# Preparing each token tile of a fused double-linear kernel one mask quarter earlier

### What does this kernel compute?

```python
def _layernorm(x, axis=-1, eps=1e-5):
    m = jnp.mean(x, axis=axis, keepdims=True)
    v = jnp.var(x, axis=axis, keepdims=True)
    return (x - m) / jnp.sqrt(v + eps)

def attn(data, weight, mask):          # weight, mask: 4096 x 4096
    block_mask = mask.reshape(128, 32, 128, 32).astype(jnp.float32).sum(axis=(1, 3)) > 0
    elem_mask = jnp.repeat(jnp.repeat(block_mask, 32, axis=0), 32, axis=1)
    return jnp.einsum('bsk,nk->bsn', data, weight * elem_mask)

def ffn(x, weight, bias):              # forward: only the sign of the weight counts
    return jnp.einsum('bsi,oi->bso', x, jnp.sign(weight)) + bias

x = data                               # 2 x 8192 x 4096, float32
x = x + _layernorm(attn(_layernorm(x), w1, mask))
x = x + _layernorm(ffn(_layernorm(x), w2, bias))
```

### What was edited?

The load of x tile 0 moves ahead of the first mask pieces, and every further load, and the statistics, of tile j+1 move to where tile j's stood in the loop over the mask quarters. TensorE transposes tile 0 in quarter 0 behind the mask bits, and tile j+1 at the end of quarter j, behind the products of that quarter; tile 4 comes behind the products of quarter 3 instead of amid them. GpSimd works out the scales of tiles 5 and 6 each directly ahead of that tile's normalisation, and the scale of tile 7 ahead of tile 6's; before, it was that of tile 5 ahead of tile 4's, and so on. ScalarE's program is the same.

```diff
--- before.py
+++ after.py
@@ -383,14 +383,16 @@
                 s.dma_start(xhalf(k, h), x_d[k * 128:(k + 1) * 128, h * 2048:(h + 1) * 2048]
                             ).then_inc(sem["ldX%d" % k], 16)
 
+            load_x(0, 0)
+            load_x(0, 1)
             for j in range(4):
                 for g in range(4 * j, 4 * j + 4):
                     load_mask(g)
-                load_x(j, 0)
-                load_x(j, 1)
+                load_x(j + 1, 0)
+                load_x(j + 1, 1)
                 for p in range(4 * j, 4 * j + 4):
                     load_w1(p)
-            for k in range(4, 8):
+            for k in range(5, 8):
                 load_x(k, 0)
                 load_x(k, 1)
             load_x(8, 0)
@@ -494,18 +496,18 @@
                 t.matmul(pb[:, 7 * 512 + 128:7 * 512 + 256], SEL[:, :],
                          BTD[:, j * 128:(j + 1) * 128], start=True, stop=True
                          ).then_inc(sem["msk_mm"], 1)
-                start_transposes(j, range(4))
+                if j == 0:
+                    start_transposes(0, range(4))
                 t.wait_ge(sem["tev"], 4 * j + 4)
                 for b in range(2 * j):
                     visit(j, j, b, b == 0, False)
-                if j == 3:
-                    start_transposes(4, range(4))
                 for b in (2 * j, 2 * j + 1):
                     wait_block_ready(t, b)
                     for k in range(j + 1):
                         ins = visit(k, k, b, b == 0, b == 7)
                         if b == 7:
                             ins.then_inc(sem["mm"], 1)
+                start_transposes(j + 1, range(4))
             for k in range(4, 16):
                 t.wait_ge(sem["tev"], 4 * k + 4)
                 t.wait_ge(sem["ev1"], k - 3)
@@ -684,12 +686,13 @@
                 v.bn_stats(BNST[:, c:c + 6], YS[:, i * 512:(i + 1) * 512]).then_inc(sem["bns"], 1)
 
 
+            x_stats(0)
             for j in range(4):
                 for g in range(4 * j, 4 * j + 4):
                     mask_piece(g)
                 v.wait_ge(sem["msk_mm"], 2 * j + 1)
                 mask_bits(7, j, 1)
-                x_stats(j)
+                x_stats(j + 1)
                 v.wait_ge(sem["msk_mm"], 2 * j + 2)
                 v.tensor_copy(ME[:, j * 128:(j + 1) * 128], pb[:, 7 * 512 + 128:7 * 512 + 256]
                               ).then_inc(sem["rdy_me"], 1)
@@ -698,7 +701,7 @@
                     v.wait_ge(sem["msk_rd"], 16)
                 for p in range(4 * j, 4 * j + 4):
                     weight_piece(p)
-            for k in range(4, 16):
+            for k in range(5, 16):
                 x_stats(k)
                 if k >= 8:
                     mask_piece(2 * k)
@@ -1021,9 +1024,9 @@
                                 ).then_inc(sem["stO%d" % (k % 3)], 16)
 
             for k in range(16):
-                if k < 5:
+                if k < 7:
                     x_scale(k)
-                if 4 <= k < 15:
+                if 6 <= k < 15:
                     x_scale(k + 1)
                 norm1(k)
                 if k == 10:
```

### What does the profiler show before the change?

The page is one execution under the profiler, slowest core; times in us unless marked ns, Lnnn a source line. Parts: engine busy times, 40 slices in busy tenths (PEclk is TensorE's granted clock), DMA queues, the critical chain, the costliest instruction groups (busy, mean ns, idle before and its releaser), DMA issues.

```text
span 1972.5 us, 26135 instructions; the slowest of 8 cores (1960.3 to 1972.5 us)
## 1 busy us (share of the span) xinstructions
PE 1858.3 (94%) x9483; PEld 876.1 (44%) x9483; DVE 966.7 (49%) x1441; ACT 483.9 (25%) x449; POOL 230.0 (12%) x420
## 2 busy tenths in 40 slices
PE   1469999999999999999999999999999999999996
PEld 1235544444444444444444444444444444444442
DVE  4586487856554441365562544334452243342465
ACT  1236600000000000033246444344321011110032
POOL 2334300000001110110110000000001011000110
PEclk9579999999999999999999999999999999999998
DMA  9978688967799874477879988998872655552474
GB/s 296 287 245 269 207 270 272 318 216 240 252 287 303 256 232 142 159 260 251 266 242 277 302 276 289 300 292 274 269 243 84 215 213 214 198 198 70 134 281 166
DMA packets 121791, 471.53 MB, mean 239 GB/s; under 512 B 13600, under 2 KB 13616, under 8 KB 106304
## 3 DMA queue, kind: packets, MB, share of 16 engines
q1 hardware_dynamic: 85248, 289.44, 46.9%
q0 software_dynamic: 36416, 180.41, 25.3%
HBM read 354.46 MB, written 115.34 MB: 238 GB/s over the span
## 4 chain that ended last, share of the span: by engine, by line
PE 91%; DVE 2%; POOL 2%; DMA 2%; ACT 2%; issue 1%; DVEq 0%; SPq 0%; POOLq 0%; ACTq 0%
PE pb L472 88%; PE pb L462 2%; DVE BNX L668 1%; DMA HT<-x 1%; ACT HT L834 1%; ACT HT L881 1%; POOL NTG L962 1%; POOL HT L971 1%; DMA ST<-x 0%; PE pb L454 0%; DMA RING<-x 0%; POOL NTG L961 0%; POOL RS L958 0%; DVEq L185 0%; POOL RS L963 0%
## 5 line engine op out<-in xcount | busy, mean ns | idle before, releaser
L472 PE MATMUL pb<-RING,HT 128*128 128x512 bf16 (+1 forms) x8192 | 1784.9, 380 | 6.8 <-ACT HT L834 5.4
L472 PEld LDWEIGHTS pb<-RING,HT 128*128 128x128 bf16 x8192 | 799.8, 98 | 970.1 <-issue 21.9
L757 DVE TENSOR_TENSOR YS<-pb,RR 128x512 bf16<-128x512 f32 x112 | 77.3, 692 | 338.0 <-PE pb L472 337.9
L684 DVE BATCH_NORM_STATS2 BNST<-YS 128x6 f32<-128x512 bf16 x240 | 150.3, 681 | 151.8 <-ACT YS L844 150.6
L844 ACT ACTIVATE YS<-pb 128x512 bf16<-128x512 f32 x128 | 74.7, 600 | 545.5 <-PE pb L472 545.2
L660 DVE TENSOR_TENSOR RING<-ST,ME 128x1024 bf16<-128x1024 f32 x122 | 145.3, 1221 | 102.7 <-PE pb L472 70.5
L850 ACT ACTIVATE RING<-ST 128x1024 fp8e4<-128x1024 f32 x128 | 132.0, 1067 | 174.5 <-DMA ST<-w2s 169.9
L636 DVE TENSOR_REDUCE RR<-ST 128x32 f32<-128x1024 int32 x120 | 142.7, 1211 | 35.8 <-DMA ST<-mask 34.5
L873 ACT ACTIVATE ST<-HT,NM,RS 128x2048 f32<-128x2048 bf16 x32 | 65.5, 2087 | 382.3 <-DVE NM L628 380.5
L834 ACT ACTIVATE HT<-pb 128x1024 bf16<-128x1024 bf16 x128 | 122.3, 1041 | 132.0 <-PE pb L462 132.0
L462 PE MATMUL pb<-IDN,HT 128*128 128x128 bf16 x1024 | 73.0, 233 | 71.1 <-ACT HT L881 62.5
(11 more groups left out here) (53 smaller groups left out, 349.4 us busy)
## 6 DMA issues: line engine op xcount, KB each, us to landing
ST<-w2s SPq DMA_DIRECT2D x128, 512.0 KB, 12.8
ST<-w1s SPq DMA_DIRECT2D x122, 512.0 KB, 10.6
ST<-mask SPq DMA_DIRECT2D x120, 512.0 KB, 9.3
ST<-x POOLq DMA_DIRECT2D x64, 512.0 KB, 10.6
out<-ST POOLq DMA_DIRECT2D x32, 1024.0 KB, 5.5
HT<-x SPq DMA_DIRECT2D x24, 1024.0 KB, 19.0
y1d<-YS POOLq DMA_DIRECT2D x32, 512.0 KB, 4.0
c1d<-RING POOLq DMA_DIRECT2D x32, 512.0 KB, 9.4
```

Source lines behind the costliest of these rows:

```text
L472: ins = t.matmul(bank(b), HT[:, c:c + 128], w[:, e * 512:(e + 1) * 512], start=(first and e == 0), stop=(last and e == 3))
L684: v.bn_stats(BNST[:, c:c + 6], YS[:, i * 512:(i + 1) * 512]).then_inc(sem["bns"], 1)
L757: v.tensor_tensor(YS[:, i * 512:(i + 1) * 512], bank(i), BIA[:, (slab % 2) * 512:(slab % 2) * 512 + 512], op=OP.add).then_inc(sem["ev2"], 1)
```

### How long did it take before?

| | us |
|---|---|
| median of 3 runs | 1977.79 |
| fastest run | 1975.43 |
| profiled execution, its own time | 1974.07 |
| profiled execution, span of the slowest core (core 5) | 1972.5 |
| TensorE matmuls busy in it | 1858.3 (94%) |
| VectorE busy | 966.7 (49%) |
| ScalarE busy | 483.9 (25%) |
| GpSimd busy | 230.0 (12%) |
| DMA queues of all kinds, mean 239 GB/s | 471.53 MB |

### What happened to the run time?

Run time went down by 1.4%.

| | before | after |
|---|---|---|
| median of 5 runs, us | 1977.79 | 1950.22 |
| fastest run, us | 1975.21 | 1947.96 |
| slowest core of the profiled execution (core 5), us | 1972.5 | 1948.7 |
| granted clock of core 5, mean | 0.978 | 0.985 |

The ratio of the times is 0.9864, 95% interval 0.9847 to 0.9881: 1.4% faster, about 27 us; the spans of the two profiled executions differ by 23.8 us. In one of the five runs on each side a whole die was slowed, and such runs are left out of every ratio. TensorE's matmuls are busy 1859.5 us after and 1858.3 before, so the gain is idle time.

A forecast was written before the change was run, and what follows sets the result against it. Until 145 us a serial lap, run four times, was taken to bound the kernel, with TensorE waiting 62.5 us for normalisation. Unit 2 about 19 us earlier, kept to the end, gave 1977.8 less 19: 1959 us, range 1951 to 1970.

The forecast's parts named there:

- The laps: Opening's mask quarters: about 5 + 7.5 + 2.1 + 5.5 + 1 = 21 us each, against 28 and 33 before.
- the last lap: Third to fourth mask sums, 68 to 93 us: about 25 us, since 24 products must follow the weights.
- The stretch from the fourth sums to tile 4's first products: Statistics and masking 10 us, 32 products 7 to 14, tile 4's transposes 5.5; products resume near 119 us instead of 142.
- tile 5's normalisation behind it: After tile 4's transposes: tile 5's normalisation stands behind these evictions and gives back about 3 us.
- Nothing later gives it back.: From unit 2's products (252.24 us before) to the end: they start about 19 us earlier and that lead is kept.
- The rival with the longer queue: Queue ahead of each weight quarter and loads of tiles 8 to 15 absorb the lead; time stays 1975 us; no separate chance.

### Why the prediction had the mechanism right and the gain too small

The kernel went from 1977.79 to 1950.22 us, ratio 0.9864 (0.9847 to 0.9881). The forecast was 1959 us, with 1951 to 1970 as its range: faster by 19 us, where 27 were measured, 0.8 us outside the range.

**The main cause of the gain.** Before, each mask quarter of the opening was one serial chain: mask sums on TensorE, statistics of a tile on VectorE, scale on GpSimd, normalisation on ScalarE, transposes, products, next mask sums. TensorE waited for the normalisation four times, 62.5 us in all. With x loaded and its statistics taken one tile ahead, that wait is 6.7 us, while the first sums come 10.2 us later and the products wait 18.0 us for masked weights. The distance between mask sums (a lap) falls from 28 and 33 us to 19.9 and 18.9, and unit 2, the first work behind the opening's 16 tiles, starts its products 25.9 us earlier (226.35 against 252.24 on core 5). After that point the remaining span is 1720.3 us before and 1722.3 after, so the lead reaches the end nearly whole.

**Which part does it.** Two parts: the early loads and the early statistics. The early loads alone gave a ratio of 1.0020 (1.0009 to 1.0031). The whole change without the early loads gave 1.0015 (0.9997 to 1.0033). The two together, with nothing else, gave 0.9896 (0.9874 to 0.9917). The statistics moved all by themselves were not run. TensorE's new order, which the prediction counted among the parts that shorten the lap, can be put back at no cost: 0.9864 (0.9848 to 0.9880). GpSimd's can too: 0.9862 (0.9844 to 0.9879). With both of these in their old places, tile 4's transposes wait 8.00 us amid the last quarter, and unit 2 starts 4.4 us later as a mean over six cores, which is the likely source of the 6 us between 0.9896 and 0.9864. So it is not the place of the transposes that breaks the chain. With TensorE's old order and early statistics, tiles 1 to 3 had their normalisation done when TensorE got to them: their transposes started without a wait for it.

**The laps, the step that failed.** The prediction priced a shortened lap as the sum of what was left of the engines' chain: statistics 5, scale 7.5, normalisation 2.1, transposes 5.5 and 1 more, about 21 us, and about 25 us for the last lap, where 24 products stand behind the masked weights. It so put the second, third and fourth sums at 46, 68 and 93 us; they came at 44.80, 64.65 and 83.55. The laps were 19.9 and 18.9 us where 22 and 25 were forecast, and that is 8.2 of the 11.4 us by which tile 5 came ahead of its forecast (113.61 against 125).

The last lap was mis-sized most, by 6 us. The prediction does not print its parts, but its 10 us for statistics and masking and 5.5 for transposes leave about 10 us for the 24 products, which is its price at the low clock (14 us for 32). They took 7.03 us. A faster clock after the change is not the reason: before it, groups of 24 products had taken 6.66 us (from 65.52) and 7.18 us (from 125.91) already. Only at the pace at which 8 products took 3.54 us (from 40.96) is 10 us right; 20 took 4.48 us where the granted clock was 1.00. The transposes took 2.98 us (80.63 to 83.61) instead of 5.5, because the sums behind them do not wait for the last eviction, as products do (1.33 us before), and because 16 of them took 1.06 us instead of 1.87, which is the 2.4 GHz level in place of the 1.2 GHz one. The granted clock of the stretch at 60 to 80 us is 0.91, where it was 0.67 before, but it is lower than before at 20 to 40 us (0.85 against 1.00).

The stretch from the fourth sums to tile 4's first products, forecast at 26 us, was nearly right (24.8), and so was tile 5's normalisation behind it. At the third group of tile 5's transposes the lead was 31.6 us and not 20.

Products as a whole did not get cheaper: the 132 products up to the first of tile 4 took 36.9 us before and 38.2 after. The transposes took about 15 us instead of 18. Of the 31.6 us of lead at tile 5, close to 30 are idle time and not clock.

**"Nothing later gives it back."** The prediction let the lead reach the end whole, and this was wrong by 5.7 us. Between tile 5 and unit 2 TensorE waits 5.6 us for GpSimd's normalisation of tiles whose x has only just arrived; the DMA share at 160 to 180 us went from 0.53 to 0.99. With 7 MB of mask transfers left out there (the second slab's masks are then wrong), the wait vanished, the same stretch took 105.8 us instead of 112.7, and one run took 1942.17 us. The prediction had named this as the way to no gain and had seen that the transfers allow the pace "but not much more", but charged nothing for it. The two errors have opposite signs: 11.4 us too little lead at tile 5 and 5.7 us given back and not foreseen. It is luck that they cancel in part, so that 19 us at unit 2 were forecast and 25.9 measured.

**The rival with the longer queue.** The prediction's way to no gain was that the longer queue ahead of each weight quarter, and the loads of tiles 8 to 15, absorb the lead. It was right that the transfers would become the limit, and wrong that they would take the lead away. 6 MB per lap at 327 GB/s is 19.2 us, against laps of 18.9 to 20.5 us, and the DMA share of the changed kernel is 0.98 to 1.01 from 20 to 120 us. With TensorE's order put back the transposes are out of the lap, TensorE waits in it, VectorE waits 2.6 to 2.9 us for x, and the lap is still 19.4 us. In the changed kernel the chain of statistics, masking, products and transposes fills the last lap too, so the two limits lie close together. By these numbers further reordering of the engine programs would hardly shorten the laps; that was not tried, and no run took transfers out of them.

**What stays open.** Whether the 5.6 us behind tile 8 are bandwidth alone, or the ring of load, statistics, scale and normalisation through the released buffers (20.3 us for two tiles after the change, 9.1 of them the load), was not told apart; leaving transfers out relieves both. Whether the GpSimd and TensorE orders together are worth the last 6 us rests on two runs of the kernel without them.

### What carries over to other kernels?

Where several engines wait in a ring, look for the datum that all of the ring is late for, here the statistics of the next tile, and move the load and the first consumer together. The loads moved alone were worth nothing, and the rest moved without the loads gained nothing and made a new wait, because a queue in program order holds a load back behind others that wait for buffers. Price the shortened stage by its next limit (here 6 MB at 327 GB/s) beside the sum of what is left in the old chain, and price TensorE's work by rows of the same work at the same place (24 products had taken 6.66 and 7.18 us) rather than at the low clock throughout. Then follow the lead to the next stage: a stage that had DMA slack at the old pace may have none at the new one.

### What did the runs show of the hardware?

GpSimd's small operations on one column took longer beside VectorE's masking than beside its reductions. GpSimd's and VectorE's timelines of the changed kernel, core 5, the same line twice:

```profile
73.85 2.13 POOL L965 TENSOR_SCALAR NTG<-NTG,VPG 128x1 f32<-128x1 f32 x1 [0.18 <-POOL NTG L964]
...
76.83 0.29 POOL L965 TENSOR_SCALAR NTG<-NTG,VPG 128x1 f32<-128x1 f32 x1 [0.18 <-POOL NTG L964]
```

```profile
73.54 2.35 DVE L662 TENSOR_TENSOR RING<-ST,ME 128x1024 bf16<-128x1024 f32 x2
75.81 4.79 DVE L638 TENSOR_REDUCE RR<-RING 128x32 f32<-128x1024 int32 x4
```

The operation takes 2.13 us while VectorE multiplies weights by the mask and 0.29 us while it reduces a mask piece. The whole scale takes 6.8 us in the laps (71.11 to 77.91), and 3.1 us at tile 10 (145.56 to 148.7), where no masking runs beside it. The Trainium skill, "GPSIMD Engine Reference", Specifications, says that GpSimd shares its interfaces to SBUF with VectorE and contends with VectorE instructions that have two SBUF inputs. The masking has two such inputs and the reduction has one, so the trace agrees; the section gives no size for it, and here it is a factor of 7 for one operation. No run varies this alone.

In the changed kernel core 5's DMA engines moved 313 to 340 GB/s in the 20 us stretches with a share of 0.98 or more, with all eight cores loading. With the order of the loads put back they fell to 160 GB/s at 40 to 60 us (share 0.59), with the same bytes still to be loaded, because the loads had not been issued.
